# Half of the field pairs of a recommendation tower computed with the batch on the partitions

### Which function is being tuned?

```python
e = jnp.stack([tbl_f[ids[:, f]] for f in range(32)], axis=1)          # 2048 x 32 x 64
p, q = e[:, ROW_IDX], e[:, COL_IDX]                                   # the 496 pairs
z = jnp.einsum('bne,hne,bnh->bn', p, L0_rec_kernel, q)                # 2048 x 496
h = jnp.concatenate([z, dense_ctx], axis=1)                           # 2048 x 512
h = jnp.maximum(h @ W_top1 + b_top1, 0.0)                             # 512 x 512
h = jnp.maximum(h @ W_top2 + b_top2, 0.0)                             # 512 x 256
y = h @ W_top3                                                        # 256 x 1
```

### What does the change do?

The sixteen pairs get another order. For 64 of a chunk's 120 blocks, those against the pairs 4 to 7 (from pairs 0 to 3) and 12 to 15 (from pairs 0 to 11), the roles on TensorE are exchanged: the turned embedding of 128 batch rows is the weights, and the matrices of eight fields, 512 columns, are what moves. One such event is called a quad event; there are 64 in a chunk, 16 for each of four tiles of 128 batch rows. The result has the batch on the partitions. VectorE multiplies it by the gathered rows as they lie (`nat`), into one of three `qprod` slots. Sixteen sums of 64 values are left for each batch row: for every even quad event VectorE takes them with one reduction, for every odd one ScalarE takes them with sixteen copies that accumulate. They land in `z2`, and at the chunk's end TensorE turns `z2` with eight transposes ("turn") into `misc`, from which ScalarE copies to `zs`. The sums by `sel` remain for the other 56 blocks and the inner events: 15 batches in a chunk instead of 31. Slots: `prod` 7 instead of 8, `emb` 18 instead of 20, the ring of gathered rows 4 instead of 6 (and `nat` beside it). In a chunk the events are ordered: 8 events among the pairs 0 to 3; then 16 quads merged with 8 others; then 48 quads merged one to one with 48 others. The first chunk has 16 and 8 of its quads ahead of their partners.

```diff
-XR, PR, SLOTS, RR = 3, 8, 20, 6
+XR, PR, QR, SLOTS, RR = 3, 7, 3, 18, 4
+GROUPS = [4, 12]
+PAIRS = [0, 1, 2, 3, 4, 5, 6, 7, 12, 13, 14, 15, 8, 9, 10, 11]
+QUADS = [(m, 0) for m in range(4)] + [(m, 1) for m in range(12)]
+def quads_of(g, ms):
+    return [Event("quad", m, g, t) for t in range(NT) for m in ms]
+def chunk_plan(first):
+    low = [ev for q in range(1, 4) for ev in rows_of(q, range(q))]
+    mid = [ev for q in range(5, 8) for ev in rows_of(q, range(4, q))]
+    top = [ev for q in range(13, 16) for ev in rows_of(q, range(12, q))]
+    wide = [ev for q in range(8, 12) for ev in rows_of(q, range(q))]
+    near, far, last = quads_of(0, range(4)), quads_of(1, range(8)), quads_of(1, range(8, 12))
+    if first:
+        return low + near + merge(mid, far[:8]) + far[8:16] + merge(top + wide, far[16:] + last)
+    return low + merge(mid, near) + merge(top + wide, far + last)
+def by_act(j):
+    return j % 2 == 1
 # TensorE, bilinear
+                elif ev.kind == "quad":
+                    b = p[:, 128 * ev.t:128 * (ev.t + 1)]
+                    nc.tensor.matmul(tile[:, 0, :], b[0:D], kern[0:D, col:col + 8 * D], start=True, stop=True)
+                    nc.tensor.matmul(tile[:, 1, :], b[D:2 * D], kern[D:2 * D, col:col + 8 * D],
+                                     start=True, stop=True).then_inc(tile_done, 1)
 # VectorE, multiply
+                if ev.kind == "quad":
+                    j = NQE * c + QUAD_EVENTS[c].index(e)
...
+                    if j >= QR:
+                        if by_act(j - QR):
+                            dve.wait_ge(act_summed, act_sums(j - QR + 1))
+                        else:
+                            dve.wait_ge(dve_summed, j - QR + 1 - act_sums(j - QR + 1))
+                    dve.wait_ge(tile_done, x + 1)
+                    q = nat[:, ev.q, ev.t:ev.t + 1].rearrange("p o f d -> p o (f d)")
+                    nc.vector.tensor_tensor(qprod[:, j % QR].rearrange("p (o f) d -> p o (f d)", o=2), tile[:],
+                                            q.to_broadcast([128, 2, 8 * D]), ALU.mult).then_inc(mult_done, 1)
 # VectorE, behind the multiply of the event after, for the even quads
+            def sum_quad(c, e):
...
+                nc.vector.tensor_reduce(z2[:, ev.t, at:at + 16], qprod[:, j % QR], AX.X,
+                                        ALU.add).then_inc(dve_summed, 1)
 # ScalarE, two events behind, for the odd quads, in order with its copies of misc and zacc
+            def sum_quad(c, e):
...
+                for i in range(16):
+                    done = nc.scalar.activation(qprod[:, j % QR, i, :], qprod[:, j % QR, i, :], ACT.Copy,
+                                                accum_out=z2[:, ev.t, at + i:at + i + 1])
+                done.then_inc(act_summed, 1)
 # TensorE, at events 3 and 5 of the next chunk, and in the tail
+            def turn(c, h):
...
+                for t in range(NT):
+                    done = nc.tensor.transpose(misc[:, t * 128:(t + 1) * 128], z2[:, t, 128 * h:128 * (h + 1)],
+                                               ident[:])
+                done.then_inc(misc_filled, 1)
```

More of the change, by code:

```diff
@@ L9 @@
 ACT = mybir.ActivationFunctionType
+AX = mybir.AxisListType
 B = 2048
@@ L37, in __init__, with key @@
         self.width = 2 if kind == "block" else 1
[L40 to L55, removed]
+    def key(self):
+        return (self.kind, self.m, self.q)
@@ new lines, in rows_of, with merge @@
+def rows_of(q, ms):
+    row = [Event("block", m, q) for m in ms]
+    if q % 2:
+        row.append(Event("inner", q - 1, q))
+    return row
+def quads_of(g, ms):
+    return [Event("quad", m, g, t) for t in range(NT) for m in ms]
+def merge(a, b):
+    n, out, i, j = len(a) + len(b), [], 0, 0
+    while i < len(a) or j < len(b):
+        if j >= len(b) or (i < len(a) and (i + 1) * len(b) <= (j + 1) * len(a)):
+            out.append(a[i])
+            i += 1
+        else:
+            out.append(b[j])
+            j += 1
+    assert len(out) == n
+    return out
@@ L58 @@
+PLAN = [chunk_plan(c == 0) for c in range(NCH)]
+NE = len(PLAN[0])
+KCOL, KPIECE, PIECES = {}, {}, []
+_at = _from = 0
+for _ev in PLAN[0]:
+    if _ev.key() not in KCOL:
+        if _at - _from >= 1024 or (not PIECES and _at - _from >= 256):
+            PIECES.append((_from, _at))
+            _from = _at
+        KCOL[_ev.key()] = _at
+        KPIECE[_ev.key()] = len(PIECES)
+        _at += {"block": 2 * D, "inner": D, "quad": 8 * D}[_ev.kind]
+PIECES.append((_from, _at))
+KCOLS = _at
 CTX_UNITS = CTX // 2
-UNITS = [(n, o) for n, ev in enumerate(EVENTS) for o in range(ev.width)]
@@ L60 @@
 BATCH = 8
[L61 to L64, removed]
 LAG = 3
+UNITS = [[(e, o) for e, ev in enumerate(plan) if ev.kind != "quad" for o in range(ev.width)] for plan in PLAN]
+NBATCH = len(UNITS[0]) // BATCH
+assert NBATCH * BATCH == len(UNITS[0]) and len(UNITS[0]) + CTX_UNITS == 128
@@ L68, in z_place @@
+BATCH_END = [[units[BATCH * k + BATCH - 1][0] for k in range(NBATCH)] for units in UNITS]
+NB = sum(ev.kind != "quad" for ev in PLAN[0])
+NQE = NE - NB
+BLOCKS = [[e for e, ev in enumerate(plan) if ev.kind != "quad"] for plan in PLAN]
+QUAD_EVENTS = [[e for e, ev in enumerate(plan) if ev.kind == "quad"] for plan in PLAN]
 def z_place(u):
@@ L71, in z_place @@
     return at // 64, at % 4, 2 * (at % 64 // 4)
[L74 to L86, removed]
@@ L89, in tiles_of, with selects_at, batch_of @@
[L89 to L97, removed]
+Z_END = [max(u // BATCH for u in range(len(UNITS[0])) if z_place(u)[0] == z) for z in range(2)]
+UNIT_NO = {PLAN[0][e].key() + (o,): u for u, (e, o) in enumerate(UNITS[0])}
+def selects_at(c, e):
+    return [k for k in range(NBATCH) if BATCH_END[c][k] + LAG == e]
+def batch_of(c, b):
+    e = BLOCKS[c][b]
+    return max(u // BATCH for u, (x, _) in enumerate(UNITS[c]) if x == e)
@@ new lines, in by_act, with act_sums, uses @@
+def by_act(j):
+    return j % 2 == 1
+def act_sums(j):
+    return sum(by_act(i) for i in range(j))
+def uses(c, m):
+    return [e for e, ev in enumerate(PLAN[c]) if m == ev.m or (ev.kind != "quad" and m == ev.q)]
+FIRST_USE = [{m: min(uses(c, m)) for m in range(NP)} for c in range(NCH)]
+SLOT_FREE = [{m: max(uses(c, m)) for m in range(NP)} for c in range(NCH)]
+NAT_FREE = [{(g, t): max(e for e, ev in enumerate(PLAN[c]) if ev.kind == "quad" and (ev.q, ev.t) == (g, t))
+             for g in range(2) for t in range(NT)} for c in range(NCH)]
@@ new lines @@
+LEAD = [2, 7, 7, 7]
+EARLY = 4
+PREP_BEFORE = {m: NE - 20 + 5 * i for i, m in enumerate(PAIRS[:EARLY])}
+PREP_HERE = []
+for _c in range(NCH):
+    _here, _lo = {}, 0
+    for _m in reversed(PAIRS[EARLY:]):
+        _here[_m] = max(0, FIRST_USE[_c][_m] - LEAD[_c])
+    _hi = NE
+    for _m in reversed(PAIRS[EARLY:]):
+        _here[_m] = _hi = min(_here[_m], _hi)
+    PREP_HERE.append(_here)
+TURN_AT = [3, 5]
+MLP_AT = [18, 25, 32, 39, 46, 53, 60]
+MISC_NO = {}
+for _m in PAIRS[:EARLY]:
+    MISC_NO["prep", 0, _m] = len(MISC_NO)
@@ new lines @@
+for _c in range(NCH):
+    for _e in range(NE):
+        for _m in PAIRS[EARLY:]:
+            if PREP_HERE[_c][_m] == _e:
+                MISC_NO["prep", _c, _m] = len(MISC_NO)
+        for _m in PAIRS[:EARLY]:
+            if PREP_BEFORE[_m] == _e and _c < LAST:
+                MISC_NO["prep", _c + 1, _m] = len(MISC_NO)
+        if _c and _e in TURN_AT:
+            MISC_NO["turn", _c - 1, TURN_AT.index(_e)] = len(MISC_NO)
+        if _c and _e in MLP_AT:
+            MISC_NO["mlp", _c - 1, MLP_AT.index(_e)] = len(MISC_NO)
@@ L100, in dlrm_tower @@
+for _h in range(2):
+    MISC_NO["turn", LAST, _h] = len(MISC_NO)
 def dlrm_tower(nc, dense_t, ids, tables, w1, b1, w2, b2, w3, kmat, ident_in, sel_in, out):
@@ L133, in dlrm_tower @@
         consts_in = sem("consts_in")
-        k_in = {q: sem(f"k_in{q}") for q in range(1, NP)}
+        k_in = [sem(f"k_in{i}") for i in range(len(PIECES))]
         gathered = [sem(f"gathered{i}") for i in range(RR)]
-        prep_filled = sem("prep_filled")
-        prep_kept = sem("prep_kept")
+        nat_in = [[sem(f"nat_in{g}_{t}") for t in range(NT)] for g in range(len(GROUPS))]
+        misc_filled = sem("misc_filled")
+        misc_kept = sem("misc_kept")
         tile_done = sem("tile_done")
@@ L150, in slot, with ring_no, group_of, prep_kept_count @@
         def slot(c, m):
-            return (NP * c + m) % SLOTS
+            return (NP * c + PAIRS.index(m)) % SLOTS
+        def ring_no(c, m):
+            return len(RING) * c + RING.index(m)
+        def group_of(m):
+            return next(g for g, first in enumerate(GROUPS) if first <= m < first + 4)
+        def prep_kept_count(c, m):
+            return MISC_NO["prep", c, m] + 1
         def tail_bank(step):
@@ L158, in _, with gather_rows, gather_pair, gather_group @@
         def _(pool):
[L159 to L162, removed]
-                for f in range(2):
[L164 to L169, removed]
-            pool.wait_ge(ids_in[0], 16)
```

(169 more changed lines are left out.)

215 lines of the change are left out of this document (121 added, 94 removed).

### Where does the old version spend its time?

How to read it: one execution, slowest core, us unless ns; L and a number is a source line. 1 busy time by engine, 2 the same in 40 slices (tenths; PEclk the granted TensorE clock), 3 DMA queues, 4 the chain that set the end, 5 groups by cost and what they waited for, 6 DMA issues and landing times.

```text
span 912.2 us, 10994 instructions
## 1 busy us (share of the span) xinstructions
PE 856.3 (94%) x4496; PEld 290.6 (32%) x4496; DVE 602.2 (66%) x544; ACT 66.8 (7%) x109; POOL 483.5 (53%) x516
## 2 busy tenths in 40 slices
PE   0169999999999999999999999999999999999999
PEld 0023333333333333333333333333333333333333
DVE  0037787888764478878774377888775458788860
ACT  0000000000011100000001100000110110000002
POOL 6777777777777554434777645433777742000000
PEclk9979999999999999999999999999999999999999
DMA  8511111111111101000111100000111100000000
GB/s 286 203 26 27 29 27 27 28 27 27 27 27 27 21 18 19 14 14 17 27 28 27 24 20 18 18 13 12 26 27 28 26 16 10 1 1 1 1 1 1
DMA packets 21817, 27.71 MB, mean 30 GB/s; under 512 B 11204, under 2 KB 11716, under 8 KB 21640
## 3 DMA queue, kind: packets, MB, share of 16 engines
q0 software_dynamic: 16384, 16.81, 9.5%
q1 hardware_dynamic: 5384, 10.20, 3.1%
HBM read 26.97 MB, written 0.01 MB: 30 GB/s over the span
## 4 chain that ended last, share of the span: by engine, by line
PE 92%; POOL 5%; issue 2%; DMA 1%; ACT 0%; DVEq 0%; DVE 0%
PE tile L312 49%; PE zacc L333 25%; POOL rows L166 5%; PE misc L359 5%; PE misc L345 4%; PE tile L317 3%; PE misc L364 2%; PE tile L405 1%; PE tile L414 1%; PE tile L314 1%; PE misc L368 1%; PE tile L409 0%; DMA rows<-in_tbl,ids_sb 0%; DMA ids_sb<-in_ids 0%; PE misc L421 0%
## 5 line engine op out<-in xcount | busy, mean ns | idle before, releaser
L285 DVE TENSOR_TENSOR prod<-tile,emb 128x1024 f32<-128x1024 f32 x480 | 559.8, 1217 | 273.0 <-PE tile L314 270.3
L166 POOL DMA_INDIRECT rows<-in_tbl,ids_sb x512 | 483.3, 944 | 275.4 <-issue 150.2
L314 PE MATMUL tile<-emb,kern 64*128 64x512 f32 x960 | 470.8, 617 | 0.0
L312 PE MATMUL tile<-emb,kern 64*128 64x512 f32 x960 | 470.7, 617 | 0.0
L312 PEld LDWEIGHTS tile<-emb,kern 64*128 64x128 f32 x960 | 162.9, 187 | 266.9 <-issue 148.0
L333 PE MATMUL zacc<-prod,sel 128*32 128x512 f32 x1984 | 238.5, 598 | 1.7 <-DVE prod L290 1.7
L314 PEld LDWEIGHTS tile<-emb,kern 64*128 64x128 f32 x960 | 162.9, 187 | 0.0
L333 PEld LDWEIGHTS zacc<-prod,sel 128*32 128x32 f32 x1984 | 51.8, 109 | 170.9 <-issue 84.0
L345 PE MATMUL misc<-ident,rows 128*128 128x128 f32 x256 | 44.6, 300 | 50.0 <-DMA rows<-in_tbl,ids_sb 50.0
L222 ACT COPY emb<-misc 128x512 f32<-128x512 f32 x64 | 37.5, 585 | 564.5 <-PE misc L345 564.5
L345 PEld LDWEIGHTS misc<-ident,rows 128*128 128x128 f32 x256 | 28.6, 148 | 98.8 <-issue 94.3
(11 more groups left out here) (20 smaller groups left out, 57.2 us busy)
## 6 DMA issues: line engine op xcount, KB each, us to landing
rows<-in_tbl,ids_sb POOLq DMA_INDIRECT x512
w_sb<-in_w SPq DMA_DIRECT2D x1, 1024.0 KB, 19.7
kern<-in_kmat SPq DMA_DIRECT2D x1, 992.0 KB, 17.9
kern<-in_kmat SPq DMA_DIRECT2D x1, 896.0 KB, 15.9
kern<-in_kmat SPq DMA_DIRECT2D x1, 864.0 KB, 13.9
kern<-in_kmat SPq DMA_DIRECT2D x1, 768.0 KB, 11.7
kern<-in_kmat SPq DMA_DIRECT2D x1, 736.0 KB, 10.0
kern<-in_kmat SPq DMA_DIRECT2D x1, 640.0 KB, 8.6
```

Source lines behind the costliest of these rows:

```text
L166: pool.indirect_dma_start(rows[:, p % RR, n, f, :], None, tables[field], bass.IndirectOffsetOnAxis(ap=ids_sb[:, t, field:field + 1], axis= ...
L285: nc.vector.tensor_tensor(prod[:, s, :, 0:n], tile[:, :, 0:n], q.to_broadcast([128, 2, n]), ALU.mult).then_inc(mult_done, 1)
L312: nc.tensor.matmul(tile[:, 0, 0:n], kern[0:D, ev.col:ev.col + 2 * D], p[0:D], start=True, stop=True)
L314: nc.tensor.matmul(tile[:, 1, 0:n], kern[D:2 * D, ev.col:ev.col + 2 * D], p[D:2 * D], start=True, stop=True).then_inc(tile_done, 1)
```

### What were the times without the change?

| what | before |
|---|---|
| time, median of 3 runs | 913.19 us (912.91 to 913.84) |
| time of the profiled execution | 914.0 us |
| span in the profile | 912.2 us |
| mean granted TensorE clock | 0.993 |
| chain that ended last, by engine | PE 92%, POOL 5%, issue 2%, DMA 1% |
| chain that ended last, largest lines | PE tile L312 49%, PE zacc L333 25%, POOL rows L166 5% |

### What was predicted before the run?

VectorE was taken to bound the changed kernel, in place of TensorE: 40 us start, 758 us busy, 25 us waits and 27 us tail make 850 us, with 815 to 930 as the range.

### Did it help?

The edit cost 1.1% of the run time.

The changed kernel takes 923.39 us (median of 4 runs, 922.46 to 924.84), the kernel before 913.05 us in the same comparison (912.76 to 913.84): a ratio of 1.0113, 95% interval 1.0096 to 1.0131. It is slower by 1.1%; 850 us were predicted, with 815 to 930 as the range. The profiled execution has a span of 920.7 us at a mean granted TensorE clock of 0.970.

A forecast was written before the change was run, and what follows sets the result against it.

The forecast's parts named there:

- start and tail: VectorE before its first multiply and after its last work: about 40 us until the first gathers, some 27 us with the perceptron's end.
- TensorE's saving: On TensorE, 64 of 124 batches of sums go, 123 us; 32 added transposes cost 6 us; busy time falls to 739 us.
- VectorE's load: VectorE keeps 512 multiplies and gains 128 reductions of about 1.2 us, together 156 us, making 758 us busy.
- ScalarE's price: On ScalarE, 0.2 to 0.4 us a copy with its sum, 3.2 to 6.4 us a quad event; up to about 5 stays hidden.
- The way to a slower kernel by ScalarE's throughput: At 0.4 us a copy ScalarE needs 886 us and bounds every quad stretch: about 960 us; any slower result had 0.22.
- I allow 25 us for its waits on TensorE and on the three slots: VectorE's waits for TensorE and for the three slots, put at 25 us in the sum for the whole kernel.

### Why was the prediction wrong?

The main cause: the change makes VectorE nearly as full as TensorE (738 and 788 us busy) with only three tiles between them, so that what used to vanish in VectorE's slack now holds up the kernel. Between its first and its last operation VectorE stands still for 102 us; the prediction allowed 25. These 77 us are more than the 71 by which the predicted 850 us fell short of the profiled span of 920.7: start and tail were 8 and 6 too small, VectorE's busy time 20 too large. The start was put too early: in the kernel before, too, VectorE's first multiply came at 47.8 us and not at 40. The tail has grown by ScalarE's last sum, which stands ahead of the last turnings, and by the clock that fell there; with ScalarE's sums cut in three chunks it was 27.0 us again.

- *TensorE's saving.* Dropping 16 of 31 batches of sums in a chunk was to take 123 us and did: 238.5 to 115.4 us. But the prediction carried the block's 0.98 us over to events that TensorE no longer does back to back. In the trace before, blocks in a row start every 0.86 us; one that begins after a wait for a free tile in the trace after takes 1.12 from start to end. The average of an event rose to 1.08 to 1.10 us, also in the second half of the third chunk, where the granted clock was 1.00, and TensorE ended at 788 us busy, not 739.
- *VectorE's load.* A reduction of 1024 values was taken at the price of a multiply, 1.2 us. It measures 1.20 us, and one such operation starts every 1.13 us. Predicted 758 us busy, measured 738. With the reductions of three chunks cut to a sixteenth the kernel still took 896.3 us: they are the largest added cost, yet VectorE gave up 93 us for a gain of 27. In the third chunk the first half got no shorter (109 us, and 106 with all reductions), and in the second TensorE, 95 of 97 us busy, was just behind.
- *ScalarE's price.* 0.2 to 0.4 us were allowed for a copy with its sum. One starts every 0.24 us, 3.85 us for a quad event, near the low end. The way to a slower kernel by ScalarE's throughput, at 0.4 us and about 960 us, did not come about; that 923.4 us lies inside the range of 815 to 930 is therefore luck. The Trainium skill gives 186 ns + 0.833 ns an element for an ACTIVATE with immediate scale and bias (ScalarE: Activation LUTs, What ACT_TABLE_LOAD costs), an estimate of 239 ns for 64 elements; the trace has 241. The same place of the Trainium skill says that ACTIVATEs back to back overlap by about 93 ns; here one starts every 240 ns, with a read of the accumulator (187 ns) behind each.
- *The step that failed: "I allow 25 us for its waits on TensorE and on the three slots".* It took the busy sums of the engines over the whole kernel and let the larger one rule, as if the smaller would run beside it. In the trace of the third chunk TensorE is busy for 98 us in either half, while VectorE works 78 of 106 us in the first and 106 of 107.5 in the second. The waits came to 102 us: some 85 of them are for TensorE's tiles, and the three `qprod` slots, which were feared, cost 1.3 us in all.
- *What the 102 us are.* 43 us are six gaps of 3 to 10 us, at the start of each of chunks 1 to 3 and at its event 25, where TensorE turns two pairs in a row. Two things hold those turnings up. GpSimd begins the gathers late: with the ring cut from 6 to 4 slots it waits up to 18.5 us at a time, and TensorE waits 17.2 us for rows in `nat` (3.7 with 6 slots). And ScalarE, in order, does a 3.85 us sum before it copies `misc`. With 6 slots again the kernel took 915.6 us, with ScalarE's sums cut to a sixteenth in three chunks 914.9, with both 891.3. That is 8, 8 and 32 us less, so either is enough to keep most of the gaps. One reason is that each hides the other; another is TensorE's clock, which fell in these gaps under either one: the perceptron step at event 25 took 5.1 to 6.4 us, and 3.70 in all three chunks with both taken away. The two reasons were not separated. Another 29 us are the gaps behind perceptron steps, whose 3.7 us outlast three tiles; with six of the seven steps of three chunks cut to one small matmul each the kernel took 883.6 us, and 38 of the 40 us gained came from VectorE's waits. The rest is 8 us in the first chunk, mostly behind gathers, 5 us behind batches of sums at the start of the other chunks, and 18 us in smaller gaps.
- *Not the place of the perceptron.* With its steps spread over the whole chunk the kernel took 916.1 us, 7 less. Behind its steps VectorE had gaps of 1.5 to 1.7 us also in the half of a chunk where VectorE sets the pace.

What was not tried: more than three tiles, which would test the main cause directly, and the two edits to ring and ScalarE's sums together with the cut in the perceptron. That their gains would add up to the predicted time is therefore not shown; the step at event 25 has a part in both.

### What carries over to other kernels?

Work moved from a full engine to a half-empty one also takes away the slack that hid everything else; once two engines are both nearly full (here 86% and 80% of the span), sum stage by stage which of them waits, and count each burst on the producer that is longer than the buffers between them as an idle gap on the consumer. An engine with time to spare is still a poor place for long tasks if it has a short duty on the critical path in the same order, as ScalarE's copies of `misc` behind its 3.85 us sums. When undoing one suspect gives little and the gap stays with another releaser, take both away at once before giving either up, and look at the clock before the gain is put down to the waits alone.

### What did the runs show of the hardware?

The granted clock of TensorE fell inside these gaps and made them longer. Two windows show the same stretch of the third chunk, two turnings and a perceptron step, first in the changed kernel:

```profile
505.80:516.00 10.20, 8.83 (x18) 4.18 (x20) 1.32 (x2) 2.13 (x10) 7.76 (x9) 0.56 0.13 26
```

then with the ring of 6 and ScalarE's sums cut:

```profile
492.00:499.00 7.00, 5.65 (x22) 2.59 (x22) 3.56 (x4) 1.61 (x3) 5.48 (x6) 1.00 0.13 28
```

A third is from the changed kernel's tail, where TensorE waits for ScalarE's last sum:

```profile
890.30:897.10 6.80, 4.30 (x11) 2.64 (x12) 0.00 (x0) 3.36 (x18) 0.00 (x0) 0.50 0.01 2
```

In the first, a mean of 0.56 is mostly the lower level, 1.2 of 2.4 GHz: four transposes took 1.1 us instead of 0.66, and the step 6.39 instead of 3.70. Ahead of it TensorE had waited 1.1 us for a tile and 2.0 us for the rows. The gap is 9.85 us in the first and 4.16 in the second; the wait for the rows is 2.0 us of the difference, the slower work most of the rest. The Trainium skill has both levels and an array that goes to the lower one when idle (TensorE: Matmul & The Clock Gate, What's actually happening); the trace agrees with the two levels in that it holds both durations of the same step.
